# Turning row numbers into byte offsets on VectorE, and bringing six tiles of a lap row by row in place of five

## The chip, the cores and the metric

The kernel runs on one core of one Trainium2 chip. The metric is the device time of one execution in microseconds (us), taken as the median of several executions. The profile is of one further execution.

## The reference

A graph network with 6,250 nodes, 128 features and 106,250 edges sorted by destination. It goes through two GCN convolutions, an attention layer over edge types, a third convolution, an edge softmax followed by five diffusion hops, and a feed-forward layer. What matters here is one pattern that it repeats:

```
msg = h[src] * weight[:, None]            # one row of 128 floats for each edge
agg = segment_sum(msg, dst, n_nodes)      # added up by destination
```

In this kernel that pattern, "gather rows by `src`, scale, add by `dst`", is one function that is called seven times: for two convolutions with an edge weight, for one with no weight, and for four hops with a weight for each of eight heads. (The first hop and the attention have functions of their own, which the change does not touch.)

## The kernel before

`aggregate_phase` handles the 106,250 edges as 832 tiles of 128 edges. Sixteen tiles are a turn (four groups of four tiles), so there are 52 turns; eight turns are a lap, so there are six laps and a rest of four turns.

For each tile, 128 rows of `table` (512 bytes each, in HBM) are brought to the 128 partitions of SBUF. TensorE multiplies them with a one-hot matrix that VectorE builds, which adds up rows of one destination, and VectorE adds the product into `acc`. For the calls with a weight, VectorE first scales the gathered rows in place.

The rows come in two ways.

- **GpSimd (POOL)** issues one indirect DMA for a whole tile (line 387, `rows<-table,idx`). `rows` is a ring of four groups: the gather into a group's slot waits until TensorE is done with the group that had the slot before (semaphore `summed`, which starts four groups ahead).
- **SyncE (SP) and ScalarE (ACT)** bring single tiles row by row (`pick`, line 304 for the row numbers and line 309 for the rows). The last tile of five turns of each lap from lap 1 on, and of three turns of the rest, is such a "lone" tile: `LONE_TURN = (1, 4, 0, 3, 7)`. `pick` loads up to 24 row numbers from `lines` in SBUF into registers of the engine, and then issues 24 DMAs of one row each, whose source address comes out of a register. The tile for a lap is brought during the lap before, after the same buffer was consumed. Of the 640 rows of a lap ACT brings tiles 0 and 1 and 96 rows of tile 4, which makes 352, and SP brings tiles 2 and 3 and 32 rows of tile 4 (`SP_SHARE`), which makes 288, in equal parts of 36 for each turn (`pace`).

SP has a second duty: at each turn it waits until the turn's sixteen tiles are summed (line 334), issues the load of the list of row numbers that POOL needs two turns later (`idx`, line 335), and then issues its 36 rows. Rows and lists stand in one queue in program order. ACT does nothing else in this phase; it waits for a buffer to be consumed and issues rows, lap by lap.

At the start of a call SP loads two index lists (line 317) and the row numbers of the lone tiles (`lines`, line 322, one DMA for each of the five), on semaphore `lines_loaded`. SP and ACT wait for it before their first row. VectorE copies the iota to PSUM (line 478), builds two groups of one-hots (line 84), clears `acc` in the four hops (line 483) or builds flags in the second call (`make_flags`), and then scales the first group (line 427).

Of the kernel before, what the change touches and what calls it, by code (L numbers as in the profile page):

```python
# [19 lines left out]
N_NODES, N_EDGES = 6250, 106250  # L20
F = 128
# [191 lines left out]
LAP = 8  # L213
MEALS = TURNS // LAP
REST = TURNS - MEALS * LAP
LONE_TURN = (1, 4, 0, 3, 7)
LONE = len(LONE_TURN)
ROWS_AT_ONCE = 24
SP_SHARE = 32


def lap_turns(engine, body, behind=None):

    for n in range(LAP):
        body(0, n, False)
    if behind is not None:
        behind(0)
    with engine.Fori(1, MEALS - 1) as lap:
        for n in range(LAP):
            body(lap, n, False)  # L230
        if behind is not None:
            behind(lap)
    for lap in range(MEALS - 1, MEALS + 1):
        for n in range(LAP if lap < MEALS else REST):
            body(lap, n, lap == MEALS)
        if behind is not None:
            behind(lap)


def lone_tile(lap, n):  # L240

    if isinstance(lap, int) and lap == 0:
        return None
    return LONE_TURN.index(n) if n in LONE_TURN else None


def aggregate_phase(nc, env, table, scale, clear, flags=None):
# [6 lines left out]
    with ExitStack() as ctx:  # L254
        tag = env.tag(ctx)

        def sb(name, shape, dt=F32):
            return ctx.enter_context(nc.sbuf_tensor(name + tag, shape, dt))

        def sem(name):  # L260
            return env.semaphore(name + tag)

        rows = sb("rows", [P, RING, GT, F])
        lone = sb("lone", [P, LONE, F])
        lines = sb("lines", [1, LONE, MEALS, P], I32)
        idx = sb("idx", [P, 2, RING, GT], I32)
        onehot = sb("onehot", [P, RING, GT, P])
        ready_mark = sb("ready_mark", [P, 1])
# [2 lines left out]
        iota_copied, lines_loaded = sem("iota_copied"), sem("lines_loaded")  # L271
# [20 lines left out]
        def fetched_by(lap, n, k):  # L292
            if k < RING - 1:
                return (lap * LAP + n) * full + full
            if isinstance(lap, int) and lap == 0:
                return n * full + full
            part = sum(full - 16 if m in LONE_TURN else full for m in range(n + 1))
            return lap * lap_full + (LAP * full - lap_full + part)

        def consumed(lap, x):  # L300
            return lap * LAP * RING + LONE_TURN[x] * RING + RING + RING

        def pick(engine, kind, x, lap, first, end):
            _, nodes = nc.values_load_multi_w_load_instructions(
                lines[0:1, x, bass.ds(lap, 1), first:end].rearrange("o l p -> o (l p)"), engines=(kind,),
                min_val=0, max_val=N_NODES - 1,
                skip_runtime_bounds_check_because="a source is a node's number, and the padding is 0")
            for i, node in enumerate(nodes):
                engine.dma_start(lone[first + i:first + i + 1, x, :], table[bass.ds(node, 1), :]
                                 ).then_inc(lone_fetched[x], 16)  # L310

        block = ctx.enter_context(nc.Block())
# [1 line left out]
        @block.sync  # L314
        def _(sp):
            for turn in range(2):
                sp.dma_start(idx[:, turn, :, :].rearrange("p k u -> p (k u)"), env.ins["src_turns"][turn]
                             ).then_inc(idx_loaded[turn], 16)
            for x in range(LONE):
                t = LAP * TURN + LONE_TURN[x] * TURN + TURN - 1  # L320
                count = len(range(t, NT, LAP * TURN))
                sp.dma_start(lines[0:1, x, 0:count, :], env.ins["src_lines"][:, t:t + (count - 1) * LAP * TURN + 1:LAP * TURN, :]
                             ).then_inc(lines_loaded, 16)
            if flags == "make":
                sp.dma_start(sides[:, :, :], env.ins["dst_sides"]).then_inc(sides_loaded, 16)
                sp.dma_start(ends, env.ins["dst_ends"].unsqueeze(0)).then_inc(sides_loaded, 16)
            sp.wait_ge(lines_loaded, 16 * LONE)

            pace = (2 * P + SP_SHARE) // LAP

            def body(lap, n, rest):
                turn = lap * LAP + n
                if not (rest and n >= REST - 2):
                    sp.wait_ge(summed, turn * RING + RING + RING)
                    sp.dma_start(idx[:, n % 2, :, :].rearrange("p k u -> p (k u)"),
                                 env.ins["src_turns"][bass.ds(turn + 2, 1), :, :].rearrange("a p u -> (a p) u")
                                 ).then_inc(idx_loaded[n % 2], 16)
                if rest:
                    return
                first_lap, last_lap = isinstance(lap, int) and lap == 0, isinstance(lap, int) and lap == MEALS - 1  # L340
                a, b = n * pace, (n + 1) * pace
                for i, (x, size) in enumerate(((2, P), (3, P), (4, SP_SHARE))):
                    first, end = max(a - i * P, 0), min(b - i * P, size)
                    if first < end and not (last_lap and LONE_TURN[x] >= REST):
                        if first == 0 and not first_lap:
                            sp.wait_ge(summed, consumed(lap, x))
                        for part in range(first, end, ROWS_AT_ONCE):
                            pick(sp, mybir.EngineType.SP, x, lap, part, min(end, part + ROWS_AT_ONCE))
            lap_turns(sp, body)
            if flags == "make":  # L350
                for kind, made, rows_, tiles in ((1, kept_made, kept, tile_kept), (0, open_made, open_, tile_open)):
                    sp.wait_ge(made, 1)
                    sp.dma_start(env.rowflags[kind].rearrange("(b p) w -> p b w", p=P),
                                 rows_.rearrange("p (b w) -> p b w", b=RB)).then_inc(flags_stored, 16)
                    sp.dma_start(env.tileflags[kind:kind + 1, :, :],
                                 tiles.rearrange("p (j t) -> p j t", j=3)).then_inc(flags_stored, 16)
                sp.wait_ge(flags_stored, 64)

        @block.scalar
        def _(act):  # L360
            act.wait_ge(lines_loaded, 16 * LONE)

            def fetch(lap):
                if isinstance(lap, int) and lap == MEALS:
                    return
                first_lap, last_lap = isinstance(lap, int) and lap == 0, isinstance(lap, int) and lap == MEALS - 1
                for x, begin in ((0, 0), (1, 0), (4, SP_SHARE)):
                    if last_lap and LONE_TURN[x] >= REST:
                        continue
                    if not first_lap:  # L370
                        act.wait_ge(summed, consumed(lap, x))
                    for first in range(begin, P, ROWS_AT_ONCE):
                        pick(act, mybir.EngineType.Activation, x, lap, first, min(P, first + ROWS_AT_ONCE))
            lap_turns(act, lambda lap, n, rest: None, fetch)
# [42 lines left out]
        def _(dve):  # L417
# [58 lines left out]
                V.tensor_scalar(tile_open, tile_kept, -1.0, BIG, ALU.add, ALU.mult).then_inc(open_made, 1)  # L476

            nc.vector.tensor_copy(iota_near[:, :], env.iota[:, :]).then_inc(iota_copied, 1)
            dve.wait_ge(iota_copied, 1)
            for g in range(AHEAD):  # L480
                build(g, g)
# [1507 lines left out]
def program(nc, ins, out):  # L1989
# [4 lines left out]
    with ExitStack() as ctx:  # L1994
# [41 lines left out]

        node_phase(nc, env, "start")
        aggregate_phase(nc, env, env.Htab, "edge", False)
        node_phase(nc, env, "conv1")
        aggregate_phase(nc, env, env.Htab, "edge", False, "make")  # L2040
        node_phase(nc, env, "conv2")

# [3 lines left out]
        node_phase(nc, env, "attend")  # L2046

        aggregate_phase(nc, env, env.Htab, None, False)
        node_phase(nc, env, "conv3")

# [67 lines left out]
```

## Time and profile before

| what | value |
|---|---|
| median of 3 executions | 10658.97 us (10656.67 to 10662.16) |
| the profiled execution, its own time | 10680.17 us |
| its span | 10678.3 us |
| TensorE busy | 5223.9 us (49% of the span) |
| VectorE busy | 5739.2 us (54%) |
| ScalarE busy | 1930.9 us (18%) |
| GpSimd busy | 7210.1 us (68%) |
| HBM traffic over the span | 84 GB/s |

The span is the profiled execution from its first instruction to its last. Instructions that issue DMAs on SP and ACT, and register instructions, are not counted as busy, so a queue can be full while its engine shows no busy time. "SPq" and "ACTq" in a row mean the instruction stream of SP or ACT that issues DMAs. FUSED_REGOPS is register arithmetic, MOVE a register copy, TENSOR_LOAD a load from SBUF into registers.

### The profile page before, as it was taken

To read this page: it belongs to the slowest core of one execution; us is meant where nothing else is said; L and a number is where in the kernel's file an instruction comes from. 1 tells how busy PE (TensorE), PEld (TensorE's weight loads), DVE (VectorE), ACT (ScalarE), POOL (GpSimd) and SP (SyncE) were. 2 spreads that over 40 slices of the span, in tenths; PEclk is the share of its full clock that TensorE was granted. 3 is DMA by queue.
4 is the path that set the end of the run, shared out by engine and by line. 5 is a ranking of instruction groups with operands and counts; after the bars stand their busy time and mean duration, and the time that the engine had idled before them with its cause. 6 is when DMAs were issued, how large, how long until landed. Compare 5 with 4: busy or idle time off the path is not lost. (4 is left out here: it accounts for less than half of the span.)

```text
span 10678.3 us, 207377 instructions
## 1 busy us (share of the span) xinstructions
PE 5223.9 (49%) x24370; PEld 4411.2 (41%) x24370; DVE 5739.2 (54%) x17435; ACT 1930.9 (18%) x5120; POOL 7210.1 (68%) x7605
## 2 busy tenths in 40 slices
PE   1344434448777744443677744443444444444445
PEld 1333333334566633332566643333333333333333
DVE  6444554454677743334688864444444444444444
ACT  4000000003677720002566620000000000000002
POOL 7777677760677747772577747776777677767771
PEclk9999955558677755555777765555555555555556
DMA  1222212214666622111666632222222222122211
GB/s 38 57 56 56 57 54 56 56 57 180 185 177 177 177 57 56 56 56 45 163 176 177 176 97 56 56 56 59 56 56 56 59 56 56 56 59 56 56 56 37
DMA packets 819105, 889.11 MB, mean 83 GB/s; under 512 B 297386, under 2 KB 665304, under 8 KB 811450
## 3 DMA queue, kind: packets, MB, share of 16 engines
q0 software_dynamic: 259968, 590.81, 19.7%
q1 hardware_dynamic: 531324, 279.49, 9.3%
q14 instruction: 1299, 10.64, 0.3%
q10 hardware_dynamic: 26432, 6.82, 0.3%
q8 instruction: 82, 1.34, 0.1%
HBM read 779.49 MB, written 117.36 MB: 84 GB/s over the span
## 5 line engine op out<-in xcount | busy, mean ns | idle before, releaser
L411 PE MATMUL sums<-onehot,rows 128*128 128x128 f32 x11256 | 2921.3, 440 | 4147.3 <-DVE rows L427 3237.3
L411 PEld LDWEIGHTS sums<-onehot,rows 128*128 128x128 f32 x11256 | 2510.5, 328 | 4558.7 <-DVE rows L427 2065.8
L387 POOL DMA_INDIRECT rows<-Ftab,idx x3216 | 3054.4, 950 | 1024.2 <-issue 951.4
L387 POOL DMA_INDIRECT rows<-Htab,idx x2412 | 2296.3, 952 | 832.4 <-issue 678.1
L506 DVE TENSOR_TENSOR acc<-acc,sums 128x128 f32 x5824 | 1669.6, 287 | 1178.9 <-PE sums L411 559.4
L427 DVE TENSOR_TENSOR rows<-rows,W 128x512 f32<-128x512 f32 x832 | 567.4, 682 | 1712.0 <-DMA rows<-Ftab,idx 1666.5
L654 POOL DMA_INDIRECT big<-Ktab,idx x832 | 792.1, 952 | 557.0 <-DMA idx<-kidx_groups 304.3
L654 POOL DMA_INDIRECT big<-FTtab,idx x832 | 820.5, 986 | 426.7 <-issue 229.7
L84 DVE TENSOR_TENSOR onehot<-iota_near,dloc 128x512 f32<-128x512 f32 x1456 | 994.2, 683 | 0.3
L427 DVE TENSOR_TENSOR rows<-rows,eweight 128x512 f32<-128x512 f32 (+1 forms) x416 | 283.3, 681 | 869.1 <-DMA rows<-Htab,idx 846.4
L690 PE MATMUL want<-win,spread 128*128 128x128 f32 (+1 forms) x3328 | 659.9, 358 | 146.7 <-ACT spread L780 111.6
L705 PE MATMUL sums<-onehot,big 128*128 128x128 f32 x3328 | 677.5, 370 | 110.7 <-ACT big L762 87.6
L705 PEld LDWEIGHTS sums<-onehot,big 128*128 128x128 f32 x3328 | 622.1, 278 | 143.2 <-issue 111.6
L690 PEld LDWEIGHTS want<-win,spread 128*128 128x128 f32 x3328 | 556.4, 249 | 202.1 <-issue 120.4
L1429 ACT COPY staged<-acc 128x512 f32 (+1 forms) x28 | 17.3, 618 | 3182.3 <-PEq L1467 3124.0
L769 ACT ACTIVATE onehot<-iota,dloc 128x128 f32<-128x128 f32 x1664 | 526.8, 388 | 12.0 <-PEq L662 12.0
L830 DVE TENSOR_TENSOR acc<-acc,sums 128x128 f32 x1664 | 454.9, 273 | 46.5 <-issue 10.3
L1307 ACT ACTIVATE root_a<-root_a 128x4 f32<-128x4 f32 x70 | 13.7, 202 | 2205.3 <-DVE root_a L1294 2205.3
L1429 POOL COPY staged<-acc 128x512 f32 (+1 forms) x98 | 59.3, 608 | 440.2 <-PEq L1467 169.4
L842 DVE TENSOR_TENSOR big<-big,want 128x512 f32<-128x512 f32 x416 | 278.5, 669 | 102.3 <-PE want L690 27.0
L780 ACT COPY spread<-flip 128x512 f32<-128x512 f32 x416 | 241.6, 581 | 424.0 <-PE flip L716 410.6
L874 DVE TENSOR_REDUCE score<-big 128x4 f32<-128x512 f32 (+1 forms) x416 | 279.4, 672 | 0.1
(262 smaller groups left out, 5369.7 us busy)
## 6 DMA issues: line engine op xcount, KB each, us to landing
lone<-Ftab ACTq DMA_DIRECT2D x7552, 0.5 KB
lone<-Ftab SPq DMA_DIRECT2D x6784, 0.5 KB
lone<-Htab ACTq DMA_DIRECT2D x5664, 0.5 KB
lone<-Htab SPq DMA_DIRECT2D x5088, 0.5 KB
win<-Dtab SPq DMA_DIRECT2D x832, 68.0 KB
win<-Qtab SPq DMA_DIRECT2D x832, 64.0 KB
rows<-Ftab,idx POOLq DMA_INDIRECT x3216
Ktab<-kv SPq DMA_DIRECT2D x49, 1024.0 KB
```

The source lines that it names most:

```text
L84: return nc.vector.tensor_tensor(out, columns.unsqueeze(1).to_broadcast([P, GT, P]), env.dloc[:, bass.ds(first_tile, GT)].unsqueeze(2).to_ ...
L387: nc.gpsimd.indirect_dma_start(rows[:, k, u, :], None, table, bass.IndirectOffsetOnAxis(ap=idx[:, n % 2, k, u:u + 1], axis=0)).then_inc(fe ...
L411: ins = nc.tensor.matmul(sums[:, k % BANKS, u, :], lhsT=lhsT, rhs=onehot[:, k, u, :], start=True, stop=True)
L427: return nc.vector.tensor_tensor(v, v, w.unsqueeze(2).to_broadcast([P, v.shape[1], v.shape[2]]), ALU.mult)
L506: nc.vector.tensor_tensor(a, a, sums[:, k % BANKS, u, :], ALU.add).then_inc(added, 1)
L654: nc.gpsimd.indirect_dma_start(rows[:, slot(third, k), u, :], None, table, bass.IndirectOffsetOnAxis(ap=idx[:, k, u:u + 1], axis=0)).then_ ...
L690: ins = nc.tensor.matmul(want[:, (k + 1) % 2, u, 0:width], lhsT=spread[:, (k + 1) % 2, u, :], rhs=win[:, (k + 1) % RING, u, :], start=True ...
L705: ins = nc.tensor.matmul(sums[:, k % 2, u, :], lhsT=rows[:, slot(third + 1, k), u, width:full], rhs=onehot[:, slot(third + 1, k), u, :], s ...
L769: ins = nc.scalar.activation(onehot[:, at, u, :], env.iota[:, :], ACT.Abs, bias=env.dloc[:, bass.ds(n * GT + u, 1)], scale=-1.0)
L830: V.tensor_tensor(env.acc[:, col], env.acc[:, col], sums[:, (k + 1) % 2, u, :], ALU.add).then_inc(added, 1)
L842: V.tensor_tensor(head_rows, head_rows, want[:, k % 2, :, 0:F], ALU.mult).then_inc(multiplied, 1)
L874: V.tensor_reduce(score[:, k * GT:(k + 1) * GT, :], head_rows.rearrange("p u (h d) -> p u h d", h=H), AX.X, ALU.add).then_inc(scored, 1)
```

## The change

Three things are changed in `aggregate_phase`.

- After `lines` has landed, VectorE shifts its numbers left by nine bits in place (a row has 512 bytes), once for each call, in two instructions on one partition: 4 x 6 x 128 numbers and 2 x 5 x 128. SP and ACT now wait for that (`lines_scaled`) instead of for the load. VectorE itself waits for the load, ahead of its first one-hot.
- `pick` addresses the table and the buffer as bytes: the register's value is the offset itself, where before it was a row number.
- Six tiles of a lap are lone instead of five: `LONE_TURN = (1, 3, 0, 2, 5, 6)`. ACT brings tiles 0, 1 and 5 and 32 rows of tile 4 (416 rows for each lap), SP brings tiles 2 and 3 and 96 rows of tile 4 (352 rows, 44 for each turn). In the rest of four turns all four end in a lone tile.

```diff
-LONE_TURN = (1, 4, 0, 3, 7)
+LONE_TURN = (1, 3, 0, 2, 5, 6)
 LONE = len(LONE_TURN)
 ROWS_AT_ONCE = 24
-SP_SHARE = 32
+SP_SHARE = 96
+ROW_BYTES = 4 * F
...
+        lines_scaled = sem("lines_scaled")
+        bytes_of_table = table.bitcast(mybir.dt.uint8).rearrange("n b -> (n b)").unsqueeze(0)
+        lone_bytes = lone[:, :, :].bitcast(mybir.dt.uint8)
...
-                min_val=0, max_val=N_NODES - 1,
+                min_val=0, max_val=(N_NODES - 1) * ROW_BYTES,
...
-                engine.dma_start(lone[first + i:first + i + 1, x, :], table[bass.ds(node, 1), :]
+                engine.dma_start(lone_bytes[first + i:first + i + 1, x, :], bytes_of_table[:, bass.ds(node, ROW_BYTES)]
                                  ).then_inc(lone_fetched[x], 16)
...
-            sp.wait_ge(lines_loaded, 16 * LONE)
+            sp.wait_ge(lines_scaled, 1)
...
-            act.wait_ge(lines_loaded, 16 * LONE)
+            act.wait_ge(lines_scaled, 1)
...
-                for x, begin in ((0, 0), (1, 0), (4, SP_SHARE)):
+                for x, begin in ((0, 0), (1, 0), (4, SP_SHARE), (5, 0)):
...
             nc.vector.tensor_copy(iota_near[:, :], env.iota[:, :]).then_inc(iota_copied, 1)
+            dve.wait_ge(lines_loaded, 16 * LONE)
+            short = min(x for x in range(LONE) if LONE_TURN[x] >= REST)
+            for part in (lines[:, 0:short, :, :], lines[:, short:LONE, 0:MEALS - 1, :]):
+                ins = nc.vector.tensor_scalar(part, part, ROW_BYTES.bit_length() - 1, None, ALU.logical_shift_left)
+            ins.then_inc(lines_scaled, 1)
             dve.wait_ge(iota_copied, 1)
```

## Rows read from the trace of the kernel before

**Rows 1.** The page's costliest groups: the gathers of the seven calls.
```profile
L387 POOL DMA_INDIRECT rows<-Ftab,idx x3216 | 3054.4, 950 | 1024.2 <-issue 951.4
L387 POOL DMA_INDIRECT rows<-Htab,idx x2412 | 2296.3, 952 | 832.4 <-issue 678.1
```

**Rows 2.** Line 387 in the third call: durations (ns), first and last start (us).
```profile
L387 POOL DMA_INDIRECT rows<-Htab,idx x804: 941/945/973, 3882.9 to 4887.1; - x161
```

**Rows 3.** Line 309 (the single rows) in the third call: ns min/median/max, first and last start.
```profile
L309 ACTq DMA_DIRECT2D lone<-Htab x1888: 213/213/531, 3888.6 to 4805.4; - x189
L309 SPq FUSED_REGOPS  x1696: 37/37/47, 3908.4 to 4818.0; - x189
...
L309 SPq DMA_DIRECT2D lone<-Htab x1696: 224/228/310, 3908.6 to 4818.1; - x189
```

**Rows 4.** SP's timeline over four rows: start, length to the last one's end (us).
```profile
4216.29 1.46 SPq L309 DMA_DIRECT2D lone<-Htab  x4
```

**Rows 5.** SP's timeline, turns 15 to 20 of the third call.
```profile
4200.44 0.36 SPq L335 DMA_DIRECT2D idx<-in_src_turns  x1
...
4222.11 0.36 SPq L335 DMA_DIRECT2D idx<-in_src_turns  x1
4224.41 16.09 SPq L309 DMA_DIRECT2D lone<-Htab  x36
...
4296.96 0.36 SPq L335 DMA_DIRECT2D idx<-in_src_turns  x1
```

**Rows 6.** Who SP waited for, 4200 to 4820: total, times, longest (us).
```profile
SPq L335 <- PE sums L411: 11.9, 15, 2.0
```

**Rows 7.** POOL's timeline: the first gather of turn 17 of the third call.
```profile
4215.55 0.94 POOL L387 DMA_INDIRECT rows<-Htab,idx  x1 [0.30 <-issue]
```

**Rows 8.** Line 304 on SP: loads of 12 and of 20 row numbers (ns).
```profile
L304 SPq TENSOR_LOAD <-lines x1: 909/909/909, 4234.7 to 4234.7; - x1
...
L304 SPq TENSOR_LOAD <-lines x1: 1358/1358/1358, 4278.8 to 4278.8; - x1
```

**Rows 9.** Line 304 on ACT, 4083 to 4250: a lap from its first instruction on.
```profile
L304 ACTq FUSED_REGOPS  x17: 51/51/51, 4083.9 to 4250.0; - x17
L304 ACTq TENSOR_LOAD <-lines x16: 743/1692/1773, 4084.0 to 4236.5; - x16
```

**Rows 10.** TensorE on the last lone tile of the third call, 4890 to 4896.
```profile
L411 PE MATMUL sums<-onehot,lone x2: 421/421/421, 4892.5 to 4892.7; 128*128 128x128 f32 x2
```

**Rows 11.** VectorE's timeline at the start of the second call (`make_flags`).
```profile
1343.31 1.01 DVE L459 TENSOR_TENSOR big<-rowdstf 128x889 f32<-128x889 f32 x1
...
1347.57 1.08 DVE L463 CAST big<-big 1x1792 f32<-1x1792 int32 x1 [1.25 <-DMA big<-in_dst_ends]
...
1356.02 1.56 DVE L475 TENSOR_SCALAR big<-big 128x2695 f32<-128x2695 f32 x1 [0.15 <-DVE W L473]
1357.50 1.54 DVE L476 TENSOR_SCALAR W<-W 1x2688 f32<-1x2688 f32 x1
1358.96 0.67 DVE L427 TENSOR_TENSOR rows<-rows,eweight 128x512 f32<-128x512 f32 x1
```

**Rows 12.** POOL's timeline in the same stretch.
```profile
1343.14 4.03 POOL L387 DMA_INDIRECT rows<-Htab,idx  x1 [14.93 <-DMA idx<-in_src_turns]
...
1356.34 2.82 POOL L387 DMA_INDIRECT rows<-Htab,idx  x1 [0.30 <-issue]
```

**Rows 13.** VectorE's timeline at the start of the fifth call (a hop).
```profile
7359.08 0.29 DVE L478 COPY iota_near<-iota 128x128 f32<-128x128 f32 x1 [3.81 <-PEq L73]
...
7367.74 0.69 DVE L427 TENSOR_TENSOR rows<-rows,W 128x512 f32<-128x512 f32 x1 [0.36 <-DMA rows<-Ftab,idx]
```

**Rows 14.** SP's timeline at the start of the third call.
```profile
3880.36 0.84 SPq L317 DMA_DIRECT2D idx<-in_src_turns  x2
3881.26 3.71 SPq L322 DMA_DIRECT2D lines<-in_src_lines  x5
```

**Rows 15.** Who reads `lines` first, 3878 to 3895: ACT's first load.
```profile
L304 ACTq TENSOR_LOAD <-lines x1: 1674/1674/1674, 3886.8 to 3886.8; - x1
```

## The prediction

> **What bounds the kernel now.** I read the page's costliest groups first, to see which engine has no slack in the stretch that the change touches. POOL's indirect gathers lead: 3216 + 2412 = 5628, which is 7 calls of 804, each 0.95 us, and nearly all the idle time before them is POOL's own issue, not a wait for another engine [rows 1]. The line's own view for one call gives the cadence: 804 gathers between 3882.9 and 4887.1 are (4887.1 - 3882.9) / 803 = 1.2506 us each, and 0.95 us of work plus 0.30 us of issue is already 1.25 [rows 2, 7]. So POOL never waits for data in a call; a call lasts as long as its gathers. A turn of sixteen gathers is 20.0 us, a turn with a lone tile 18.76 us, and a lap with five lone tiles 123 x 1.2506 = 153.8 us.
>
> Next I asked whether the two queues that bring single rows could become late. SP's timeline shows a list of row numbers (L335) every 18.7 us: (4296.96 - 4222.11) / 4 = 18.71, with 36 rows between [rows 5]. That is as long as POOL's short turn. Its waits over four laps (4200 to 4820) are only 11.9 us, 3 us a lap [rows 6], so SP works 150.8 us of each 153.8. It is the second-tightest thing here, although no table of busy time shows it. ACT needs 4083.9 to 4250.0, 166.1 us, for a lap's 352 rows [rows 9], more than a POOL lap: it falls behind and lives on its head start of one lap.
>
> **The gathers saved.** From lap 1 on one more tile leaves POOL: five laps, and one in the rest (four lone tiles there instead of three). That is 6 x 1.2506 = 7.50 us a call, 52.5 us over seven calls. This holds only if SP and ACT deliver.
>
> **What a row costs now.** Before each row's DMA stands one FUSED_REGOPS of 37 ns on SP, and by the code it can only turn the row number into an address (the number times 512); a MOVE and the DMA (228 ns on SP, 213 on ACT) follow [rows 3]. Four rows in a row take (1.46 - 0.228) / 3 = 0.411 us each [rows 4]; of that 0.411 the three instructions are 0.037 + 0.029 + 0.228 = 0.294, so three gaps share 0.117, about 0.039 each. With byte offsets there is nothing to multiply. The mean is higher: 36 rows with one load of 0.91 between take 16.09, so (16.09 - 0.91 - 0.23) / 35 = 0.427 [rows 5, 8]; I read the 0.016 more as pauses that come with the number of instructions, of which a third goes. I take it that the FUSED_REGOPS goes with its gap and that third: 0.076 + 0.005 = 0.081 us a row on SP. Bounds: 0 if some register step stays, 0.037 if all gaps stay, 0.087 if the gap behind a DMA shrinks too. The DMA stays one contiguous run of 512 bytes, so I leave its 228 and 213 ns alone; that no row of this trace has a byte-typed DMA is the main unknown.
>
> **SP after.** Per lap, with s the saving per row: 150.8, plus 64 more rows at 0.427 (27.3), plus their register loads at (1.358 - 0.909) / 8 = 0.056 each (3.6) and one load instruction more (about 0.3) [rows 8], minus 352 s: 182.0 - 352 s. POOL's lap becomes 122 x 1.2506 = 152.6. For s = 0.081 SP needs 153.5 and falls 0.9 us further behind each lap; over nearly five laps (4.75) that is 4 us. What is late then is the list for two turns on. At turn 15, where SP is on time, it issues that list at 4200.44 and POOL starts turn 17 at 4215.55; landing takes some 2.5 us (3880.36 to the first gather at 3882.9) [rows 2, 5, 7, 14]. That leaves 12.6 us. The jump back at a lap's end already takes about 3 us of it: the list at 4222.11 comes 21.67 us after the one before, where POOL's turn is 18.76 [rows 5]. So 4 + 3 = 7 us of lateness fits in 12.6, and I cost SP at nothing, but 3 ns of s are all the reserve: below s = 0.078 (2 us a lap) POOL begins to stall, each further ns costs 352 x 4.75 ns = 1.7 us a call, 12 us in all, and at s = 0.0745 the whole gain is gone.
>
> **ACT after.** 166.1 plus 64 rows at no more than 0.411 (26.3), two loads of 24 and two of 8 (2 x 1.69 + 2 x 0.74 = 4.9 [rows 9]), minus 416 x 0.067 (its saving: 37 ns and a gap of 0.03, since its DMA is 15 ns shorter and its gaps look narrower) = 169 us. In lap 1 it must wait for turn 1 to be summed, about 204 us into the call; four laps and two tiles of 52 us later it has the last tile, at 204 + 676 + 104 = 984 us. That tile is multiplied at 4892.5 - 3880.4 = 1012 us now [rows 10, 14], at about 1006 then. 22 us to spare, so nothing.
>
> **The shift, and a price that the diff hides.** It is two instructions on one partition, 3072 and 1280 numbers. Two one-input instructions on one partition give a rate: 1792 in 1.08 us and 2688 in 1.54 us, 0.51 ns a number and 0.16 us fixed [rows 11], so 1.74 + 0.82 = 2.6 us; at the rate of the two-input instruction there (889 in 1.01 us) it would be 5.0. It starts when the sixth load of `lines` has landed: ACT's first use is at 3886.8, 6.4 us into the call [rows 14, 15]; one issue more (3.71 / 5 = 0.74) makes 7.1. VectorE is done at about 9.8, and the two one-hots behind it at 11.1. In a hop the first scaling now starts 7367.74 - 7359.08 = 8.7 us in [rows 13], with the clearing (5.4 us) before it; it moves to 17 to 18, its group is summed 3 us later, at 21, and POOL needs that slot after sixteen gathers, at 2.5 + 20.0 = 22.5. Nothing is lost. In the second call the flags stand between: first scaling at 1358.96, 18.2 us in, moves to about 26 to 27; the slot is needed at about 30 since POOL is slow there; I take 1 us. SP's and ACT's later start is covered by lap 0, in which no tile is lone.
>
> But POOL is gathering while the shift runs. In the second call two one-input instructions fill 1356.02 to 1359.04, and the gather that starts at 1356.34 takes 2.82 us instead of 0.95, ending at 1359.16, just after them; three two-input ones from 1343.31 on go with a gather of 4.03 us [rows 11, 12]. So VectorE blocks POOL there by 1.87 and 3.08 us. The shift is 2.6 us; by when the gather comes to need the port it loses 0.8 to 2.6. I take 1.5 us a call, 10.5 in all (bounds 0 and 5 us a call).
>
> The Trainium skill (SBUF — State Buffer, Who interferes with whom) states an exclusive lock: GpSimd is fully blocked while VectorE runs a one-input instruction in its two-port mode, for instance a tensor_scalar. The gather of 2.82 us agrees. By that rule taken at full length the shift costs 2.6 us a call, and the sum would be -33 where mine is -41. The page also infers that two-input instructions leave descriptor writing alone; the gather of 4.03 us speaks against it, and the trace decides.
>
> **The sum.** -52.5 + 10.5 + 1 = -41 us. Made against the profiled execution: 10680.2 - 41 = 10639. The median of the runs is 21 us lower than that execution (0.2%), so the same step gives 10659 - 41 = 10618 us.
>
> **The rivals.**
> - *SP becomes the bound.* The saving per row is real but under 0.078 us: lists of row numbers come late and POOL waits on idx. At s = 0.0737 the time is 10659 - 41 + 4.3 x 12 = 10670, at 0.070 10714. For it: SP is 98% full, and the steady gaps alone give 0.076, which costs 24 us. Against: a queue with a third fewer instructions should also pause less.
> - *The register step stays, or a byte-typed row costs more than the step saved* (the change does not do what it says; this is the one on the slower side). At s = 0 SP needs 182.0 against 152.6, 29 us a lap late; 4.75 laps less the 10 us of cover are 130 us a call, 7 x 130 - 41 = +869: about 11,530 us. It decides from s = 0.0745 down. For it: no such DMA in this trace. Against: the multiplication is the only work before a row, and the run is contiguous.
> - *The shift blocks POOL longer*, up to 5 us a call: -52.5 + 35 + 3 = -14, 10645.
> - *The shift blocks nothing* (it runs on one partition at one number a cycle): -52, 10607.
>
> **How the numbers follow.** My forecast 0.61; SP the bound 0.15; the step stays or the byte row is dear 0.11; longer block 0.06; no block 0.07. A measurement of this kernel tells about 0.2%, 21 us, from no change. Faster: 0.61 + 0.07 + a little of SP's case (0.02) = 0.70. Same: the longer block and a third of SP's case, 0.11. Slower: the rest, 0.19. The likeliest case's own range is 10606 to 10634 (lock 0 to 2.6 us a call, a few us of stall). The range that leaves out no more than 2 in 10 reaches from no block, 10604, to SP the bound at s = 0.0737, 10670.
>
> **What would show it.** Line 309 without FUSED_REGOPS and the DMAs still at 213 and 228 ns; rows on SP about 0.335 us apart when nothing pauses; 798 gathers a call at 1.251 us; one gather of 2 to 3 us near the start of each call beside a TENSOR_SCALAR; SP's lists some 7 us late by lap 5 and POOL not waiting for them. Wrong would be: DMAs of rows longer than 0.3 us, POOL waits on idx of several us a turn, or TensorE waiting for a lone tile.

## The result, and the profile after

The changed kernel takes 11023.16 us (median of 4, 11020.91 to 11024.29) where the kernel before took 10659.19 us (median of 4, 10656.67 to 10662.16): 1.0342 times as long, 95% interval 1.0329 to 1.0354, or 364 us slower. The prediction was 10618 us with a range of 10604 to 10670.

The page's gathers come first again (busy, mean ns, then the idle time before them and what ended most of it). They answer to [rows 1].

```profile
L391 POOL DMA_INDIRECT rows<-Ftab,idx x3192 | 3081.1, 965 | 1191.0 <-issue 848.7
L391 POOL DMA_INDIRECT rows<-Htab,idx x2394 | 2310.1, 965 | 963.3 <-issue 632.5
```

These two lines hold the whole loss. Idle time before gathers is 2154.3 us where it was 1856.6 [rows 1]. Since 42 gathers fewer also save 42 x 0.30 = 12.6 us of gaps, POOL waits 310 us more. Busy time is 5391.2 where it was 5350.7, although 42 x 0.951 = 39.9 us should be gone: the gathers that remain take 80 us longer. The saving is 52.5, so 310 + 80 - 52.5 = 338 us; the span grew by 11020.6 - 10678.3 = 342. Two losses are to be explained, then: POOL waits (310 us, 44 a call), and gathers that last longer (80 us, 11.5 a call).

Who POOL waited for, over the whole run, line 391 (total, times, longest):

```profile
POOL rows L391 <- DMA idx<-in_src_turns: 476.4, 174, 56.1
...
POOL rows L391 <- PE sums L415: 196.8, 573, 4.7
```

Before, the wait for `idx` came 14 times, nearly all of its 142.8 us at the starts of the calls:

```profile
POOL rows L387 <- DMA idx<-in_src_turns: 142.8, 14, 55.9
```

Now it comes 174 times: lists of row numbers are late. The prediction had named that as the sign of an SP that cannot keep up, so I looked at SP next. First its rows in the third call (ns min/median/max, first and last start; [rows 3]), then three rows in its timeline [rows 4]:

```profile
L313 ACTq DMA_DIRECT2D lone<-Htab x2336: 213/214/531, 3990.7 to 4971.6; - x195
L313 SPq MOVE lone<-Htab x2016: 29/29/38, 4009.3 to 4942.2; - x184
L313 SPq DMA_DIRECT2D lone<-Htab x2016: 224/228/552, 4009.4 to 4942.2; - x184
```
```profile
4216.06 0.87 SPq L313 DMA_DIRECT2D lone<-Htab  x3
```

FUSED_REGOPS is gone from the line, the DMAs cost what they did, and a row takes (0.87 - 0.228) / 2 = 0.32 us where it took 0.411. Then SP's waits over four laps, 4300 to 4960, which answers to [rows 6]:

```profile
SPq L339 <- PE sums L415: 70.7, 24, 8.5
```

SP has more time to spare than before (11.9 us in four laps then): it stands ready and waits for a turn to be summed before it may issue a list. So the lists are late because sums are late, and TensorE is only half busy. SP's and POOL's timelines over one list:

```profile
4447.99 0.37 SPq L339 DMA_DIRECT2D idx<-in_src_turns  x1
```
```profile
4468.70 0.36 SPq L339 DMA_DIRECT2D idx<-in_src_turns  x1
4470.86 16.05 SPq L313 DMA_DIRECT2D lone<-Htab  x44
4489.88 0.36 SPq L339 DMA_DIRECT2D idx<-in_src_turns  x1
```
```profile
4455.64 0.95 POOL L391 DMA_INDIRECT rows<-Htab,idx  x1 [0.31 <-issue]
4458.62 0.94 POOL L391 DMA_INDIRECT rows<-Htab,idx  x1 [2.04 <-DMA idx<-in_src_turns]
...
4476.11 0.94 POOL L391 DMA_INDIRECT rows<-Htab,idx  x1 [0.31 <-issue]
4480.12 0.94 POOL L391 DMA_INDIRECT rows<-Htab,idx  x1 [3.07 <-DMA idx<-in_src_turns]
```

A turn's last gather starts at 4455.64. The list that waits for this turn's sums leaves SP at 4468.70, 13 us later. POOL needs it 8.7 us after that, when its next turn ends, and still waits until 4480.12. Before, a list left 15.1 us ahead of its turn (4200.44 to 4215.55) and nobody waited [rows 5, 7]. Two things are slow: from gather to sums, and from the list's issue to its landing. The packets of the list's DMA tell why. It has 128 packets of 64 bytes; 120 were moved between 4469.66 and 4470.03, and the last eight between 4476.65 and 4476.74. Eight of 128 are what one of sixteen DMA engines carries. As I read it, one engine is 7 us late and the other fifteen are on time; the records don't name the engine of a packet. Over all 350 lists of each kernel, worked out from the packet records:

```
median us from issue to        120th packet   last packet
before (its second profile)        1.33          1.41
after                              1.39          6.28
```

The gathers say the same. In the third call, from 3990 to 4940, 534 packets are longer than 0.6 us (1.04 on average), about three for every four of the 718 gathers of sixteen packets each; before, none was. And the packets of single rows, whether SP or ACT issued them, do not lie side by side in time: 176 of 4222 overlap the next one by more than 2 ns there, before 40 of 3529. The page's line of ACT's queue (packets, MB, share of the sixteen engines' time) gives two packets for each of its 16352 rows, one of 512 bytes and one of 4:

```profile
q10 hardware_dynamic: 32704, 8.44, 0.8%
```

So a single row is carried by one engine, not by sixteen. I read the three together so: all single rows pass, one at a time, through one DMA engine, and that same engine carries a sixteenth of every gather and every list. On that reading the packets also show the engine nearly full. Between 3990 and 4940, row packets take 312 us (74 ns each on average, 26 before) and the 534 long gather packets 555 us; together they cover 787 of the 950 us, and the other gathers' packets and the rows' small ones come on top. Before, row packets cover 93 of 910 us (3890 to 4800). Most rows still pass in 27 ns: four of five take less than 0.1 us. The time is in the gather packet that comes among them and in some of the rows.

The start of the third call, VectorE's and POOL's timelines ([rows 12] and [rows 15] for before):

```profile
3986.45 2.49 DVE L486 TENSOR_SCALAR lines<-lines 1x3072 int32<-1x3072 int32 x2 [6.16 <-DMA lines<-in_src_lines]
```
```profile
3986.17 2.15 POOL L391 DMA_INDIRECT rows<-Htab,idx  x1 [0.30 <-issue]
3988.63 1.13 POOL L391 DMA_INDIRECT rows<-Htab,idx  x1 [0.30 <-issue]
3990.06 0.94 POOL L391 DMA_INDIRECT rows<-Htab,idx  x1 [0.30 <-issue]
```

The shift takes 2.49 us and costs the gathers beside it 1.21 + 0.19 = 1.4 us; over the seven calls it is 1.2 to 1.4 each, 9 us in all.

### The profile page after: what moved, and what is told of

It reads as the page before. It is cut to its first block and busy times, and to the rows that moved or that the text cites. A ratio compares the mean times of both kernels' runs of the same rounds, so it can differ in the third digit from the quotient of the medians.

```text
span 11020.6 us, 193457 instructions
## 1 busy us (share of the span) xinstructions
PE 5219.4 (47%) x24370; PEld 4404.3 (40%) x24370; DVE 5748.4 (52%) x17485; ACT 1930.6 (18%) x5120; POOL 7244.1 (66%) x7563
```

## The experiments

Each batch ran beside runs of the kernel before on its own chip; their median is given as "before". Ratios have 95% intervals.

**The parts one by one.** First, byte offsets and the shift (here in five instructions, one for each tile) with the five tiles of before.

```diff
-                engine.dma_start(lone[first + i:first + i + 1, x, :], table[bass.ds(node, 1), :]
+                engine.dma_start(lone_bytes[first + i:first + i + 1, x, :], bytes_of_table[:, bass.ds(node, ROW_BYTES)]
...
+                ins = nc.vector.tensor_scalar(part, part, ROW_BYTES.bit_length() - 1, None, ALU.logical_shift_left)
```

> Byte offsets and the shift as in the changed kernel, but the five lone tiles of before (640 rows a lap instead of 768). Theory A (single rows of both queues go one after the other through one DMA engine, which also carries one packet of sixteen of every gather; 768 rows a lap overfill it, so gathers land late and POOL waits for lists): 640 rows fit as they did before, so the gathers land as before, and the time is that of before plus the shift's block of POOL, about 1.1 us a call: 10659 + 8 = 10667 us. Rival B (a byte-typed row is dearer for the DMA engine than a float one): gather packets of 0.6 us and more show up here too, and the time is over 10720. Rival C (the shift and the later start cost the 52 us a call): about 10970 or more.

Measured: 10723.43 us, before 10668.76, ratio 1.0052 (1.0038 to 1.0065). POOL waits no more than before (idle before gathers 1858.3 us, 1856.6 before), and the last packet of a list comes 1.39 us after its issue. So the large loss needs the sixth tile. But this part alone already costs 55 us where I had expected 8, all in the gathers' own length:

```profile
L391 POOL DMA_INDIRECT rows<-Ftab,idx x3216 | 3095.2, 962 | 1025.5 <-issue 896.1 <-PE sums L415 85.0 <-DMA idx<-in_src_turns 44.5
L391 POOL DMA_INDIRECT rows<-Htab,idx x2412 | 2311.0, 958 | 832.8 <-issue 667.2 <-DMA idx<-in_src_turns 96.8 <-PE sums L415 68.7
```

They sum to 5406.2 us busy; the second profile of before, taken for comparison with no edit, has 5328.3.

> The kernel before, profiled on the chip of these runs. It gives the baseline of two figures: how long a gather's packet takes (220 ns mean in the first profile) and how much of POOL's time goes to gathers that last longer while VectorE scales rows (2 to 4 us a call there). If the packets take 240 ns here too, the 242 to 245 of the experiments before is the chip's; if 220, the change's.

Measured: 10654.66 us in its one execution, beside a median of 10656.48. Gather packets take 241 ns there (220 in the first profile), and some 2% of a call's gathers at most have one over 0.6 us; so packets of 240 ns are no sign of the change.

Then the sixth tile with row numbers, where the register step stays and no shift is made.

```diff
-LONE_TURN = (1, 4, 0, 3, 7)
+LONE_TURN = (1, 3, 0, 2, 5, 6)
...
-SP_SHARE = 32
+SP_SHARE = 96
...
-                for x, begin in ((0, 0), (1, 0), (4, SP_SHARE)):
+                for x, begin in ((0, 0), (1, 0), (4, SP_SHARE), (5, 0)):
```

> Six lone tiles with row numbers as before: no shift, float rows, the register step stays. Theory A: SP needs some 182 us for a lap in place of 152.6 and becomes the bound, 130 us a call late: 11400 to 11600 us; but with rows at 768 per 182 us, 4.2 a microsecond, the DMA engine is not full and a group is summed some 3 to 4 us after its last gather was issued, as before. Rival B: same time, it says nothing of float rows. Rival C (shift and start): without the shift the time falls under 11023.

Measured: 11603.25 us, before 10668.76, ratio 1.0876 (1.0856 to 1.0896). Here SP is the bound: before a list it waits for sums only 32 times in the run, and POOL waits 1204.8 us for lists.

```profile
SPq L335 <- PE sums L411: 320.1, 32, 18.6
```
```profile
POOL rows L387 <- DMA idx<-in_src_turns: 1204.8, 293, 55.9
```

The lists land on time once issued (last packet 1.33 us after issue), and no gather packet of the third call is longer than 0.6 us. The prediction's rival with the register step left in gave about 11,530.

**How many rows, or how many bytes.** Six tiles, but only 96 or 112 of the 128 rows of each (576 or 672 rows for each lap), and 768 transfers of 256 bytes. What isn't brought stays zero: VectorE clears the buffers once a call.

```diff
-SP_SHARE = 96
+SP_SHARE = 72
+LONE_ROWS = 96
...
-                    for first in range(begin, P, ROWS_AT_ONCE):
+                    for first in range(begin, LONE_ROWS, ROWS_AT_ONCE):
```

> The changed kernel with only rows 0 to 95 of each lone tile brought (the other 32 are left out and stay zero): 576 rows a lap in six tiles, byte-typed, with shift; POOL has 798 gathers a call. Theory A: the engine is not full, gathers land as before, and the six gathers saved show: 10659 - 52 + 8 = 10615 us (10605 to 10635). Rival B (byte rows dearer by a fixed part): 576 dear rows could still fit, 10615 to 10700. Rival C (shift and start): 10970 or more, since both are unchanged. If instead six tiles cost through TensorE's or VectorE's extra work on lone tiles: also near 11023.

```diff
-SP_SHARE = 96
+SP_SHARE = 80
+LONE_ROWS = 112
```

> The changed kernel with 112 of 128 rows of each lone tile brought (the rest left out and zero): 672 rows a lap. Theory A with a row at some 0.17 us and a gather's packet at some 0.25 us on the one engine (768 rows and 122 gathers took 165.9 us a lap): 672 rows need 149 of 152.6 us, just under full, so POOL's waits for lists mostly vanish: 0 to 10 us a call, 10680 to 10750 us, between the 10684 of 96 rows and the 11023 of 128, and much nearer the first. If instead the loss grows evenly with rows, 10850 us.

```diff
-                engine.dma_start(lone_bytes[first + i:first + i + 1, x, :], bytes_of_table[:, bass.ds(node, ROW_BYTES)]
+                engine.dma_start(lone_bytes[first + i:first + i + 1, x, 0:ROW_BYTES // 2], bytes_of_table[:, bass.ds(node, ROW_BYTES // 2)]
```

> The changed kernel with only the first 256 bytes of each single row brought (the other half is left out and stays zero): 768 row transfers a lap as in the changed kernel, half their bytes. If a row costs the DMA engine by count: 11000 to 11023 us, nothing gained. If by bytes: the load of rows halves, the engine is not full, and the time is 10615 to 10640.

Measured:

```
rows a lap, bytes     us (before)            ratio (interval)           last packet of a list
576, 512 bytes        10684.03 (10668.76)    1.0015 (1.0005 to 1.0024)  1.37 us
672, 512 bytes        10695.07 (10656.48)    1.0037 (1.0023 to 1.0051)  1.42 us
768, 512 bytes        11023.16 (10659.19)    1.0342 (1.0329 to 1.0354)  6.28 us
768, 256 bytes        11013.82 (10668.76)    1.0323 (1.0307 to 1.0339)  6.18 us
```

Beside its own base the changed kernel loses 364 us. With half the bytes it still loses 345, with an eighth of the transfers left out 39. So between 256 and 512 bytes the number of transfers counts, not their size, with an edge between 672 and 768 rows for each lap. It isn't the sixth tile as such either: TensorE and VectorE handle six lone tiles a lap in all four kernels. The 576 rows didn't give the 10605 to 10635 us that I expected of them, though: 10684.03 is where byte rows that are dearer by a fixed part would have put it (10615 to 10700). The next two runs bear on that. With 672 rows POOL's waits are nearly gone (the first two lines: no wait for sums is longer than 0.3 us, which is the gap between two gathers anyhow, and the starts of the calls make some 140 us of the waits for lists). With 256 bytes they are all there (the last):

```profile
POOL rows L392 <- DMA idx<-in_src_turns: 168.5, 74, 55.8
POOL rows L392 <- PE sums L416: 138.6, 454, 0.3
```
```profile
POOL rows L391 <- DMA idx<-in_src_turns: 476.9, 182, 55.8
```

**The small price of the bytes.** The shift alone (by 0 bits, with its wait, on the kernel before), and rows typed as bytes alone (register step kept, no shift).

```diff
+            dve.wait_ge(lines_loaded, 16 * LONE)
...
+                ins = nc.vector.tensor_scalar(part, part, 0, None, ALU.logical_shift_left)
...
-            sp.wait_ge(lines_loaded, 16 * LONE)
+            sp.wait_ge(lines_scaled, 1)
```

> The kernel before with only the shift added (by 0 bits, so numbers stay) and the wait for it: five lone tiles, float rows, register step stays. All theories that put the 52 us a call on the DMA engine: POOL loses one gather's block of about 1.1 us a call, 10660 + 8 = 10668 us. Theory C (shift and later start are dear): 10970 or more.

```diff
-                engine.dma_start(lone[first + i:first + i + 1, x, :], table[bass.ds(node, 1), :]
+                engine.dma_start(lone_bytes[first + i:first + i + 1, x, :], bytes_of_table[:, bass.ds(node * ROW_BYTES, ROW_BYTES)]
```

> The kernel before with byte-typed rows alone: no shift, the number is multiplied by 512 in a register as before, five lone tiles. If byte-typed rows are as cheap as float rows for the DMA engine (theory A), nothing moves: 10650 to 10675 us, and the added block of gathers by VectorE's scaling stays at that of the kernel before. If byte rows are dearer (theory B), the time is near the 10723 of byte rows with five tiles and shift.

Measured: the shift 10662.42 us, ratio 1.0006 (0.9997 to 1.0016); the bytes 10661.66, ratio 1.0005 (0.9995 to 1.0015); before 10656.48. Neither can be told from no change, so byte rows as such are not dearer. The shift is made in five shorter instructions in this run, as in the five-tile byte kernel, and costs the gathers beside it 0.2 to 0.5 us a call; the two longer ones of the changed kernel cost 1.2 to 1.4. By elimination, what is left of the 55 us is the rate: without the register step rows follow each other every 0.32 us.

**Full, or only late?** With two slots for lists a list is issued when the turn two ahead of its use is summed. Four slots take the lists out of the way.

```diff
+LISTS = 4
-        idx = sb("idx", [P, 2, RING, GT], I32)
+        idx = sb("idx", [P, LISTS, RING, GT], I32)
...
-                                 env.ins["src_turns"][bass.ds(turn + 2, 1), :, :].rearrange("a p u -> (a p) u")
+                                 env.ins["src_turns"][bass.ds(turn + LISTS, 1), :, :].rearrange("a p u -> (a p) u")
```

> The changed kernel with four slots for POOL's lists of row numbers in place of two: a list is issued when the turn four ahead of its use is summed, so a turn that is summed 7 us late can no longer make a list late. All 768 row transfers of a lap stay. Theory A, what carries the rows is full (768 rows and 122 gathers need more than the 152.6 us of a POOL lap): the late landings remain, POOL's waits move from the lists to the sums of the ring, a lap stays near 165 us, and the time stays within 30 us of the changed kernel's 11023. Theory B, nothing is full and the landings are only some 7 us later than before, which the lists do not tolerate: with the lists out of the way POOL waits only where the ring of four groups is too short; of the 40 to 54 us of waits a call at least two thirds go, so 11023 - 7 x 30 = 10813 or less, down to some 10680.

Measured: 10981.84 us, before 10667.17, ratio 1.0293 (1.0276 to 1.0310). POOL's waits:

```profile
POOL rows L392 <- PE sums L416: 434.8, 718, 3.4
...
POOL rows L392 <- DMA idx<-in_src_turns: 141.6, 7, 56.1
```

The waits for lists fall from 476.4 to 141.6 us, the starts of the calls; those for sums grow from 196.8 to 434.8. The wait moved and most of the loss stayed: 41 us came back, more than the 30 that I had allowed and far less than the 210 of a queue that is only late. The last packet of a list now comes 8.29 us after its issue: nothing has been relieved. Full, not late.

The same four slots with 672 rows:

```diff
+LISTS = 4
...
-SP_SHARE = 96
+SP_SHARE = 80
+LONE_ROWS = 112
```

> The same four slots of lists in the kernel with six tiles of which 112 rows are brought (672 rows a lap; it leaves 16 rows of each lone tile out). Its waits between gathers are 0.1 to 0.9 us a call and 6 in the third, so by either theory the lists have little to give: theory A and B both 10680 to 10700, with about 5 us a call lost in the third alone given back. If it falls below 10660, the 10 to 13 us a call that I put down to gathers beside VectorE's scaling were the lists after all.

Measured: 10691.24 us, before 10667.17, ratio 1.0023 (1.0014 to 1.0033). As expected there is next to nothing in the lists below the edge. Even with a quarter of the rows left out six tiles came to no less than 1.0015 times the kernel before, so no version here beats it: the 52.5 us of saved gathers go to gathers that last longer, which come next.

**Why gathers last longer.** VectorE's scaling of a group starts when its last gather has landed. Two scalings and the gathers that follow them, in the fifth call of the five-tile byte kernel:

```profile
7607.92 0.69 DVE L431 TENSOR_TENSOR rows<-rows,W 128x512 f32<-128x512 f32 x1 [2.63 <-DMA rows<-Ftab,idx]
...
7621.94 0.69 DVE L431 TENSOR_TENSOR rows<-rows,W 128x512 f32<-128x512 f32 x1 [2.60 <-DMA rows<-Ftab,idx]
```
```profile
7608.58 0.95 POOL L391 DMA_INDIRECT rows<-Ftab,idx  x1 [0.30 <-issue]
...
7622.35 1.10 POOL L391 DMA_INDIRECT rows<-Ftab,idx  x1 [0.30 <-issue]
```

The first scaling is over at 7608.61, as the next gather starts, and that one takes its usual 0.95 us. The second still runs for 0.28 us when the next gather starts, and that gather takes 1.10. The same holds over the seven calls. These are the gathers that start while a scaling of gathered rows still has 0.1 us or more to run:

```
                             gathers   us each
before (its second profile)       55      1.07
five tiles, bytes                273      1.17
six tiles, 672 rows              279      1.17
changed kernel                   355      1.20
```

The other work of VectorE doesn't do this: in the five-tile byte kernel 927 gathers start beside an addition to `acc` and 677 beside the building of a one-hot, and both kinds take 0.946 us on average. Those two take one of their inputs from PSUM by the code (`sums`, `iota_near`); the scaling takes both from SBUF. So with faster rows more scalings run into the start of a gather; that it is because rows scatter the landings of the gathers is my reading. To try that, the scaling was left out of all seven calls.

```diff
+        scale = None
         rows = sb("rows", [P, RING, GT, F])
```

> The kernel before with VectorE's scaling of the gathered rows left out of all seven calls (the output lacks the weights; one-hots, matmuls and sums stay). By theory C a gather takes longer when a scaling starts late in it and runs into the start of the next one; before, that costs 2 to 4 us in each of the six weighted calls, so they go to the third call's 1004.3 us from first to last gather: 20 us less and about 1 us a call at the end, 10630 to 10645. It is the base for the next run.

> Byte offsets made by the shift and five tiles, with VectorE's scaling left out of all seven calls (the output lacks the weights). Theory C: the 54 to 64 us that this kernel loses with the scaling are all gathers beside scalings, so each call goes to the third's 1005.4 us and the time to within 15 us of the kernel before without scaling, about 10640 to 10655. Rival: the third call is free of the loss for another reason (no clearing, no weights in SBUF, its place) and the byte rows themselves make gathers longer: then 50 us or more remain between the two, about 10690.

> The changed kernel with VectorE's scaling left out of all seven calls (the output lacks the weights). Theory A (what carries the rows is full, whatever VectorE does): each call goes to the third's 1051 us, 40 us less than 11023 in all, about 10980, and stays some 340 us above the kernel before without scaling. Rival: late scaling, not the rows, is what makes lists and sums late, and the third call only suffers because its buffers are late from the start: then the time falls below 10800.

Measured: 10653.18 us for the kernel before (ratio 0.9986, 0.9977 to 0.9996), 10672.69 for five tiles with bytes (1.0003, 0.9993 to 1.0012), 10987.27 for the changed kernel (1.0297, 1.0280 to 1.0315), beside 10668.32 for the kernel before as it is. The gathers of the second:

```profile
L392 POOL DMA_INDIRECT rows<-Ftab,idx x3216 | 3042.6, 946 | 1024.7 <-issue 861.7 <-PE sums L416 119.3 <-DMA idx<-in_src_turns 43.7
L392 POOL DMA_INDIRECT rows<-Htab,idx x2412 | 2289.3, 949 | 832.6 <-issue 639.8 <-DMA idx<-in_src_turns 96.9 <-PE sums L416 95.9
```

5331.9 us busy, where it was 5406.2 with the scaling; the kernel before without scaling has 5318.1. The extra of the byte kernel falls from 78 to 14 us in the profiles, and in the medians from 55 to 20, where I had expected 15 at most. (The base, too, came out higher than the 10630 to 10645 that I expected of it.) Most of it is the scaling; the shift takes some 3 us of the rest from the gathers, and some 17 us were not traced further. The first profile of before was busy for 5350.7 us and its second for 5328.3, so this sum moves by 22 us from one execution to another. The changed kernel keeps 334 us over its base without any scaling: the large loss does not need it. Its gathers are 92 us shorter then (5299.1 us busy), but POOL stands idle before them for 65 us more (2219.3), and the time falls by only 36: most of what the gathers save, POOL waits.

## Why the prediction was wrong

**The step that failed** is the one that costs delivery. "This holds only if SP and ACT deliver" was taken as the whole condition for the gathers saved. The row's DMA was left as it was, since it "stays one contiguous run of 512 bytes". On the queues that held: its 228 and 213 ns stayed, and both queues do deliver. But what carries a row behind its queue was put at nothing, without a reason, and that is where 128 more rows a lap went wrong: POOL waits 310 us more, and without any scaling the kernel is still 334 us above its base.

The Trainium skill (DMA: Bandwidth & Descriptors, Why a DMA increments its semaphore by 16 and not by 1) says that a DMA issued from SP or ACT runs on k of the 16 engines, with k taken from its shape, and always on the lowest-numbered ones. The trace agrees as far as it can show it: a row has one packet of data, so k is 1, the rows of both queues keep out of each other's way, and one sixteenth of a list is late (the 120th of 128 packets at 1.39 us, the last at 6.28). The same page of the Trainium skill (Issuing engines are not separate DMA queues) holds that issuing from several engines saves only the time of issuing. This case agrees: SP and ACT issue side by side, and their rows still pass one after the other.

What a row costs that engine isn't shown. A lap of the changed kernel in the third call takes 165.9 us (turn 16 starts 316.1 us into the call, turn 40, three laps on, at 813.7). If each of its 122 gathers had a packet of 0.245 us there, the mean with 672 rows, that would leave (165.9 - 122 x 0.245) / 768 = 0.177 us for a row, and at that price 672 rows would just fit: 148.8 of 152.6 us. This is an estimate that puts the edge in the right place, but the packets don't bear it out below the edge: with 672 rows, row packets and long gather packets cover only 188 of 950 us. What each transfer costs beyond its packet stays open. That one engine is the place is read from the packets; rows spread over other engines were not tried.

**The gathers saved** were sized right: 798 gathers a call, each 1.25 us from the next where POOL doesn't wait, 52.5 us in all. They are in the result, under 390 us of other things in POOL's time.

**What a row costs** in its queue was right in its mechanism: FUSED_REGOPS goes with its gap, and a row takes 0.32 us where some 0.335 was predicted. The saving, 0.09 us, is even a little more than the upper bound of 0.087. The price of not getting it was close: 11,530 predicted for the rival, 11603.25 measured.

**SP after** is wrong in sign and in cause. Lists were to be 7 us late because SP is busy, inside 12.6 us of cover. SP is early and waits (70.7 us in four laps), and lists are late because the sums that they wait for are late, and then their own last sixteenth. The cover was counted with a landing of 2.5 us, from a row of before; the landing itself was what changed.

**ACT after** holds: in no list of waits does TensorE or VectorE wait for the DMA of a lone tile.

**The shift** was predicted at 2.6 us long and 1.5 us a call, 10.5 in all. It is 2.49 us long and costs the gathers 1.2 to 1.4 a call, 9 in all. The lock rule of the Trainium skill (SBUF — State Buffer, Who interferes with whom), taken at the full length of the shift, would make it 2.49 a call; the gathers lose about half of that. The rule itself is not refuted: no run shows for how much of its time a gather needs what VectorE holds.

**A term that was missing**: gathers beside VectorE's scaling, 80 us of POOL's time; leaving the scaling out of the changed kernel gave 36 us back. The prediction used the 4.03 us gather of [rows 12] to show that two-input instructions can block a gather, and didn't ask where VectorE's scalings, 1452 in the changed kernel, would come to lie once landings moved. The prediction cites the Trainium skill (SBUF — State Buffer, Who interferes with whom) for an inference that two-input instructions leave descriptor writing alone. The same section of the Trainium skill also says that an instruction with two SBUF inputs contends with a GpSimd instruction that reads SBUF. The trace agrees with the latter: a gather reads its row numbers from SBUF, and gathers take 5406.2 us with the scaling and 5331.9 without. Whether their descriptor writing is held up as well, no run here shows.

**The rivals.** "SP becomes the bound" fell, though its sign, POOL waiting for lists, appeared; only SP's own waits tell the two apart. "A byte-typed row costs more" fell (10661.66 beside 10656.48). So did both rivals on the shift: it costs neither nothing nor 5 us a call, and it takes 0.57 ns a number (2.49 us for 4352). What came true was not on the list: what carries the rows fills up.

## What to carry to other kernels

When work is moved to another queue, ask three times who carries it: the engine that issues, the queue, and the DMA engine behind it, and what else rides on that one. A saving of 42 gathers was lost because single rows, as the packets read, share one DMA engine with a sixteenth of every list and every gather. A late list with an idle issuer points past the issuer: compare the first and the last packet of one transfer before adding slots, since slots only move the wait (476.4 us on lists became 434.8 on sums).

## What the runs showed of the hardware

- Single-row transfers have a limit by count with a sharp edge: 672 in a lap of 152.6 us cost POOL next to nothing in waits (28 us in the run), 768 lengthen the lap to 165.9. With 256 bytes in place of 512 the kernel is as slow (11013.82 and 11023.16 us).
- Packet times don't show how near it is: row packets and a sixteenth of the gathers fill 640 x 0.026 + 123 x 0.22 = 44 us of a lap of 153.8 before, and yet a fifth more rows at the faster rate is too many. A first sign is that some gather packets are longer than 0.6 us: 62 in 950 us with 672 rows, 534 with 768.
- A wide transfer lands with its last sixteenth: lists of 8 KB land at 6.28 us in place of 1.41, while 120 of their 128 packets are done at 1.39.
- A VectorE instruction with both inputs in SBUF that still runs when a gather starts makes that gather longer (1.17 us on average in place of 0.95). One with an input in PSUM does not (0.946), nor does one that is over by then (0.95).
- The same shift of 2.4 to 2.7 us costs the gathers 0.2 to 0.5 us a call in five short one-input instructions and 1.2 to 1.4 in two long ones.
